# Queries of layer 0 spread over 109 groups of their pass instead of 100, with VectorE's rounds written out

## The chip, the cores and the metric

The kernel runs on one core of one Trainium2 chip. The metric is device time in microseconds (us) from launch to end, the median of several runs. Engines are named as in the profile: PE is TensorE's multiplications and PEld its weight loads, DVE is VectorE, ACT is ScalarE, POOL is GpSimd, SP is SyncE.

## What is computed

The reference is a graph network of two layers over N = 3125 nodes with D = 256 features and 53125 edges sorted by destination. Layer 0 adds a SAGE network of two convolutions and an attention with 8 heads of 32 features each to x; an expert layer follows, and then layer 1, which this change doesn't touch. The two parts of layer 0 that matter here, cut to their core:

```
def _sage_conv(x, edge_index, w_l, w_r, b):
    nbr_sum = segment_sum(x[src], dst, num_segments=n)
    deg = segment_sum(ones, dst, num_segments=n)
    return nbr_sum / max(deg, 1) @ w_l.T + x @ w_r.T + b
# the attention, per head; qn, kn normalized, i, j, d over 32, e over 33 (a one and the values)
kv_mod = einsum('bhni,bhnj,bhne->bhije', kn, kn, vN)
kv     = einsum('bhnd,bhne->bhde', kn, vN)
y = A*einsum('bhni,bhnj,bhije->bhne', qn, qn, kv_mod) + scale**2*Bc*einsum('bhnd,bhde->bhne', qn, kv) + scale**4*Cc*vsum
y_norm, y = y[..., :1], y[..., 1:]
out = (y / y_norm) @ Wproj.T + bproj
```

So the sum over keys is made once for each head (a matrix of 577 rows of features, of pairs, single ones and a one, by 33 columns), and each query's row of 577 features is multiplied by it.

## The kernel before, in words

The nodes lie in T = 25 tiles of P = 128 (the last has 53). The function `build` makes the stages one after the other, each with a barrier at its end. The change is in the stage `sage2_and_queries` (line 1108): the second SAGE convolution's sum over neighbours, and beside it the attention's queries. It calls `sage` (line 756), which `sage1_and_keys` (line 1007), the pass before with the keys beside it, calls too.

**The sum over neighbours.** Edges are listed in groups. A group belongs to one tile of destinations and has GROUP = 4 gathers of 128 rows of 256 floats. Eight groups (Q) are a round. GpSimd issues the four gathers of a group (line 808) into a ring of SAGE_RING = 4 groups, so for group n it waits until group n - 4 has been added. VectorE then has three sums for the group (lines 825, 829, 835): four blocks to two, two to one, and this one to its tile in `agg`. The tile's number is loaded from the list into a register. SyncE loads the list of gathers half a round at a time, as the `added` semaphore lets it (`half_lists`, line 727). A register loaded from `c.loops` holds the number of rounds after the first; it is at least FLOOR - 1 = 13.

**The queries.** There are 25 tiles of 8 heads (H0), 200 steps. ScalarE copies the tile's queries to `qf_vals` (lines 872, 873), and the head itself to `qf_feat` (`lin`, line 878). VectorE multiplies each head with shifted copies of itself (`quad`, line 884), 544 of the 577 features. TensorE turns the features (five transposes, line 1136), ScalarE copies them from PSUM (lines 1170, 1171), and TensorE multiplies them with the keys' matrix (five products, line 1144). `qf_feat` has four places (SLOTS), so VectorE's head w waits for TensorE's transposes of head w - 4. For the first head of a tile it waits too for ScalarE's copy of the tile, which comes in ScalarE's order behind the last head of the tile before. On TensorE the order is: transposes of a head, then products of the head before. A tile's last two products come one after the other. When a tile's eight heads are multiplied, VectorE divides by the norm (`dve_end`, lines 1180 and 1182). `ps_y` has two places: TensorE begins tile i when tile i - 2 has been divided.

**Who sets the order.** Each engine's order is written out by hand. VectorE's is the one of the change. In `body` a head's product stands behind the group's first sum (`extra(0)`) and another behind the second (`extra(2)`), so each group carries two heads of its tile, four groups make a tile, and 25 tiles take 100 groups. The last groups carry none. The division of a tile follows the third sum of the second group of the next tile. `loops` (line 769) writes round 0, a loop of 10 rounds, rounds 11 and 12, and a loop for the rest. TensorE and ScalarE have their own loop over the tiles (`beside_loops`), which knows nothing of the groups; only semaphores tie them to VectorE. The stage after, `layer0_join` (line 1222 ff.), loads its weights behind the barrier and multiplies `agg` and the queries.

Of the kernel before, what the change touches and what calls it, by code (L numbers as in the profile page):

```python
# [28 lines left out]
T = -(-N // P)  # L29
# [5 lines left out]
Q = 8  # L35
# [6 lines left out]
FLOOR = 14  # L42
MAX_ITERS = -(-(E + 3 * T) // ITER) + 1
# [31 lines left out]
def tile(buf, k):  # L75

    return buf[:, bass.ds(k, 1), :].rearrange("p a f -> p (a f)")


def settle(eng, c):  # L80

    eng.sem_inc(c.settled, 1)
# [620 lines left out]
H0, HD = 8, 32  # L703
# [23 lines left out]
def half_lists(sp, c, g, idx, tno, got, listed, freed):  # L727

    n = sp.value_load(c.loops[0:1, 0:1], min_val=FLOOR - 1, max_val=MAX_ITERS)

    def body(i, first):
        for b in range(2):
            if not first:
                sp.wait_ge(freed, i * Q + (b - 1) * (Q // 2))
                settle(sp, c)
            sp.dma_start(idx[:, b, :], g.slots[:, bass.ds(i * ITER + b * HALF, HALF)]).then_inc(got[b], 16)
            if b == 0:
                sp.dma_start(tno[:, bass.ds((i % RING) * Q, Q)], g.tiles[:, bass.ds(i * Q, Q)]).then_inc(listed, 16)

    body(0, True)  # L740
    with sp.Fori(0, n) as j:
        body(j + 1, False)


def whole_lists(eng, c, step):

    n = eng.value_load(c.loops[0:1, 0:1], min_val=FLOOR - 1, max_val=MAX_ITERS)
    for q in range(Q):
        step(0, q, lambda lag: q >= lag)
    with eng.Fori(0, n) as j:  # L750
        for q in range(Q):
            step(j + 1, q, lambda lag: True)
    return n + 1


def sage(nc, s, c, name, table, total, g, pre, beside):

    got = [s(f"{name}_got{b}") for b in range(2)]
    gathered = [s(f"{name}_gathered{q}") for q in range(Q)]
    listed, paired, halved, added = (s(f"{name}_{w}") for w in ("listed", "paired", "halved", "added"))  # L760
    with ExitStack() as x:
        rows_ = x.enter_context(nc.sbuf_tensor(name + "_rows", [P, SAGE_RING, GROUP, D], F32))
        idx = x.enter_context(nc.sbuf_tensor(name + "_idx", [P, 2, HALF], I32))
        tno = x.enter_context(nc.sbuf_tensor(name + "_tno", [1, RING * Q], I32))
        block = x.enter_context(nc.Block())

        made = lambda i, q: i * Q + q + 1

        def loops(eng, body):

            n = eng.value_load(c.loops[0:1, 0:1], min_val=FLOOR - 1, max_val=MAX_ITERS)
            for q in range(Q):
                body(0, q, q // 4, True)
            with eng.Fori(0, T // 2 - 2) as j:
                for q in range(Q):
                    body(j + 1, q, j * 2 + 2 + q // 4, False)
            for q in range(Q):
                body(T // 2 - 1, q, T - 3 + q // 4, False)
            for q in range(Q):
                body(T // 2, q, T - 1 if q < 4 else None, False)  # L780
            with eng.Fori(T // 2, n) as j:
                for q in range(Q):
                    body(j + 1, q, None, False, False)

        def beside_loops(eng, body):
            with eng.Fori(0, T // 2 - 1) as j:
                for side in range(2):
                    for u in range(2 * H0):
                        body(j * 2 + side, u, side)
            for i in range(T - 3, T):  # L790
                for u in range(2 * H0):
                    body(i, u, i % 2)

        @block.sync
        def _(sp):
            half_lists(sp, c, g, idx, tno, got, listed, added)

        @block.gpsimd
        def _(pool):
            def step(i, q, on):  # L800
                if on(SAGE_RING):
                    pool.wait_ge(added, made(i, q) - SAGE_RING)
                if q % 4 == 0:
                    pool.wait_ge(got[q // 4], i * 16 + 16)
                settle(pool, c)
                for u in range(GROUP):
                    k = (q % 4) * GROUP + u
                    nc.gpsimd.indirect_dma_start(rows_[:, q % SAGE_RING, u, :], None, table,  # L808
                                                 bass.IndirectOffsetOnAxis(ap=idx[:, q // 4, k:k + 1], axis=0)).then_inc(gathered[q], 16)
            whole_lists(pool, c, step)  # L810

        @block.vector
        def _(ve):
            v = nc.vector
            pre["dve"](ve)

            def body(i, q, t, first, ends=True):
                extra = (lambda u: beside["dve"](ve, t, (q % 4) * 4 + u, q // 4)) if t is not None else (lambda u: None)
                if q == 0:
                    ve.wait_ge(listed, i * 16 + 16)  # L820
                    settle(ve, c)
                to = tile(total, ve.value_load(tno[0:1, bass.ds((i % RING) * Q + q, 1)], min_val=0, max_val=T))
                a = rows_[:, q % SAGE_RING, :, :]
                ve.wait_ge(gathered[q], i * (16 * GROUP) + 16 * GROUP)
                v.tensor_tensor(a[:, 0:2, :], a[:, 0:2, :], a[:, 2:4, :], ALU.add).then_inc(paired, 1)  # L825
                extra(0)
                extra(1)
                ve.wait_ge(paired, made(i, q))
                v.tensor_tensor(a[:, 0, :], a[:, 0, :], a[:, 1, :], ALU.add).then_inc(halved, 1)
                extra(2)  # L830
                extra(3)
                ve.wait_ge(halved, made(i, q))
                if not (first and q == 0):
                    ve.wait_ge(added, made(i, q) - 1)
                v.tensor_tensor(to, to, a[:, 0, :], ALU.add).then_inc(added, 1)
                if "dve_end" in beside and ends and q % 4 == 1 and not (first and q < 4):
                    beside["dve_end"](ve, i * 2 + q // 4 - 1, 1 - q // 4)
            loops(ve, body)

        @block.tensor  # L840
        def _(pe):
            pre["pe"](pe)
            beside_loops(pe, lambda t, u, side: beside["pe"](pe, t, u, side))

        @block.scalar
        def _(ac):
            pre["act"](ac)
            beside_loops(ac, lambda t, u, side: beside["act"](ac, t, u))
# [158 lines left out]
def sage1_and_keys(nc, s, c, g):  # L1007


    with ExitStack() as x:  # L1010
# [63 lines left out]
        def dve_beside(ve, i, u, side):  # L1074
# [4 lines left out]
            elif not last_one(i):  # L1079
# [4 lines left out]

        made0 = s.known["kf_features"]
        sage(nc, s, c, "sage1", g.table_x, g.agg, g, dict(dve=dve_pre, pe=pe_pre, act=act_pre),
             dict(dve=dve_beside, pe=pe_beside, act=act_beside))
        with nc.Block() as block:
# [19 lines left out]
def sage2_and_queries(nc, s, c, g):  # L1108


    with ExitStack() as x:
# [65 lines left out]
        def dve_end(ve, i, side):  # L1177
# [5 lines left out]
                                    bcast(inv[:], HD), ALU.mult).then_inc(taken, 1)  # L1183

        sage(nc, s, c, "sage2", g.table_y, g.agg, g, dict(dve=dve_pre, pe=pe_pre, act=act_pre),
             dict(dve=dve_beside, dve_end=dve_end, pe=pe_beside, act=act_beside))


def sage1_finish(nc, s, c, g):
# [1072 lines left out]
def build(nc, io, out):  # L2262
# [22 lines left out]
    with ExitStack() as x:  # L2285
# [21 lines left out]
        with head, ExitStack() as y:  # L2307
            sb = lambda n, sh: y.enter_context(nc.sbuf_tensor(n, sh, F32))
            g.own, g.qk, g.agg = sb("own", [P, T, D]), sb("qk", [P, T, 2 * D]), sb("agg", [P, T + 1, D])
            g.mix, g.mix_w = sb("mix", [P, H0 * NB, HD + 1]), sb("mix_w", [P, H0 * NB])  # L2310
            s.close()
            sage1_and_keys(nc, s, c, g)
            sage1_finish(nc, s, c, g)
            s.close()
            sage2_and_queries(nc, s, c, g)
            s.close()
            layer0_join(nc, s, c, g)
# [94 lines left out]
```

## Time and profile before

| what | us |
|---|---|
| median of 3 runs | 4449.49 |
| lowest and highest | 4444.69, 4450.95 |
| the profiled execution's own time | 4442.55 |
| its span, first to last instruction | 4440.7 |
| TensorE busy, share of the span | 2613.3, 59% |
| VectorE busy | 2202.6, 50% |
| ScalarE busy | 1061.2, 24% |
| GpSimd busy | 2411.5, 54% |

The busy shares are means over the whole kernel, whose stages have different limits. What a change in one stage is worth is read from that stage's rows. The profile's busy time of TensorE is that of pipelined instructions with modelled ends. A row of the view in order of time has the start in us, the length in us, engine and line, the operation with its output and inputs, a count, and in brackets the idle time before it with what ended it.

### The profile page before, as it was taken

The numbers are of one execution on the slowest core, as the hardware profiler recorded it, in microseconds if no ns is written. First come the engines' busy times: TensorE is split into PE (matmuls) and PEld (weight loads), VectorE is DVE, ScalarE is ACT, GpSimd is POOL, SyncE is SP. The second block draws the span as 40 slices with busy tenths as digits, with TensorE's granted clock in tenths as the row PEclk, the third lists the DMA queues.
The fourth block names the chain that finished last, engine by engine and source line by source line (L and its number), as shares of the span: only waits on it lengthen the run. The fifth ranks groups of instructions, "written<-read, shape, count | busy, mean of one in ns | idle before, by whom it ended". The sixth has DMA issues, their size and how long they took to land. (4 is left out here: it accounts for less than half of the span.)

```text
span 4440.7 us, 61291 instructions
## 1 busy us (share of the span) xinstructions
PE 2613.3 (59%) x12706; PEld 2230.2 (50%) x12706; DVE 2202.6 (50%) x8788; ACT 1061.2 (24%) x3826; POOL 2411.5 (54%) x2443
## 2 busy tenths in 40 slices
PE   0148888239999981718992354653425555532683
PEld 0036666229999981718992243533313343322583
DVE  3457667434444443421225467677447676672122
ACT  0001111002222220101111243443314444430231
POOL 2557777747666664041111577677447777733223
PEclk9566666575555555859996675565667767665897
DMA  7533333323322333014462222222223333321544
GB/s 186 105 82 99 100 99 98 103 59 92 82 82 81 78 88 72 0 58 154 135 204 87 40 56 49 45 55 52 43 61 97 100 98 100 98 44 46 144 129 138
DMA packets 256631, 392.60 MB, mean 88 GB/s; under 512 B 94092, under 2 KB 172962, under 8 KB 256512
## 3 DMA queue, kind: packets, MB, share of 16 engines
q0 software_dynamic: 104928, 271.85, 24.0%
q1 hardware_dynamic: 88714, 73.40, 5.7%
q10 hardware_dynamic: 62870, 46.17, 4.1%
q14 instruction: 94, 0.77, 0.1%
q8 instruction: 25, 0.41, 0.0%
HBM read 331.09 MB, written 60.12 MB: 88 GB/s over the span
## 5 line engine op out<-in xcount | busy, mean ns | idle before, releaser
L2161 PE MATMUL g_ps<-g_scaled,ident 128*128 128x132 f32 (+1 forms) x1920 | 608.8, 487 | 687.1 <-ACT g_scaled L2147 687.1
L2161 PEld LDWEIGHTS g_ps<-g_scaled,ident 128*128 128x128 f32 x1920 | 450.7, 288 | 860.9 <-ACT g_scaled L2147 603.4
L808 POOL DMA_INDIRECT sage_rows<-table_y,sage_idx x480 | 492.2, 1025 | 254.0 <-issue 138.6
L2071 POOL DMA_INDIRECT g_rows<-table_g,g_idx x480 | 510.8, 1064 | 184.0 <-issue 145.9
L2071 POOL DMA_INDIRECT g_rows<-table_l,g_idx x480 | 482.3, 1005 | 197.6 <-issue 140.8
L808 POOL DMA_INDIRECT sage_rows<-table_x,sage_idx x480 | 488.2, 1017 | 175.0 <-issue 132.2
L2147 ACT ACTIVATE g_scaled<-g_rows,g_weight 128x66 f32<-128x66 f32 (+1 forms) x1920 | 535.1, 361 | 0.2
L1144 PEld LDWEIGHTS qf_y<-mix,qf_featT 128*128 128x128 f32 (+1 forms) x2000 | 448.2, 333 | 0.0
L1144 PE MATMUL qf_y<-mix,qf_featT 128*128 128x33 f32 (+1 forms) x2000 | 435.2, 390 | 0.0
L2088 DVE CUSTOM_DVE_ANT_0 g_junk<-g_mix,g_att 128x67 f32<-128x67 f32 (+1 forms) x1920 | 387.0, 257 | 0.4 <-issue 0.2
L2099 DVE TENSOR_TENSOR g_mix<-g_rows,xr 128x536 f32<-128x536 f32 (+1 forms) x240 | 236.1, 984 | 297.0 <-DMA g_rows<-table_g,g_idx 160.7
L1496 POOL DMA_INDIRECT home<-e_out,e_aim x112 | 107.6, 961 | 481.2 <-DVE e_out L1614 477.2
L1059 PE MATMUL kf_m<-pj_v,kf_feat 128*128 128x33 f32 (+1 forms) x2000 | 310.5, 323 | 84.5 <-DVE kf_feat L884 79.3
L1059 PEld LDWEIGHTS kf_m<-pj_v,kf_feat 128*128 128x128 f32 (+1 forms) x2000 | 305.5, 247 | 103.8 <-DVE kf_feat L884 86.7
L1524 PE MATMUL e_ps_h<-e_xT,e_wi 128*128 128x128 f32 x2720 | 328.1, 278 | 23.1 <-DMA e_bias_in<-in_L_ffn_b_dram 17.7
L1524 PEld LDWEIGHTS e_ps_h<-e_xT,e_wi 128*128 128x128 f32 x2720 | 322.8, 194 | 36.4 <-DMA e_bias_in<-in_L_ffn_b_dram 20.9
L825 DVE TENSOR_TENSOR sage_rows<-sage_rows 128x512 f32<-128x512 f32 x240 | 166.0, 692 | 300.6 <-DMA sage_rows<-table_x,sage_idx 208.7
L884 DVE TENSOR_TENSOR qf_feat<-qf_vals 128x544 f32<-128x544 f32 x200 | 144.5, 723 | 325.0 <-ACT qf_vals L873 266.9
L1136 PE MATMUL qf_t<-ident,qf_feat 128*128 128x128 f32 (+1 forms) x1000 | 261.3, 427 | 47.8 <-DVE qf_feat L884 46.7
L1136 PEld LDWEIGHTS qf_t<-ident,qf_feat 128*128 128x128 f32 (+1 forms) x1000 | 219.2, 253 | 57.4 <-DVE qf_feat L884 34.4
L2139 ACT ACTIVATE g_weight<-g_logits 128x10 f32<-128x10 f32 x240 | 50.6, 211 | 802.1 <-DVE g_logits L2120 802.1
L1170 ACT COPY qf_featT<-qf_t 128x512 f32<-128x512 f32 x200 | 117.2, 586 | 464.4 <-PE qf_t L1136 464.4
(485 smaller groups left out, 3867.0 us busy)
## 6 DMA issues: line engine op xcount, KB each, us to landing
e_wi<-in_L_ffn_w_dram SPq DMA_DIRECT2D x52, 512.0 KB, 4.6
e_xin<-sorted ACTq DMA_DIRECT2D x116, 129.0 KB, 2.3
e_wo<-in_L_ffn_w_dram SPq DMA_DIRECT2D x26, 512.0 KB, 4.3
e_wi<-in_L_ffn_W_dram SPq DMA_DIRECT2D x17, 512.0 KB
e_wo<-in_L_ffn_W_dram SPq DMA_DIRECT2D x17, 512.0 KB
sorted<-clear_zero ACTq DMA_DIRECT2D x1, 8448.0 KB
sage_rows<-table_x,sage_idx POOLq DMA_INDIRECT x480
sage_rows<-table_y,sage_idx POOLq DMA_INDIRECT x480, 2.8
```

Source lines behind the costliest of these rows:

```text
L808: nc.gpsimd.indirect_dma_start(rows_[:, q % SAGE_RING, u, :], None, table, bass.IndirectOffsetOnAxis(ap=idx[:, q // 4, k:k + 1], axis=0)). ...
L825: v.tensor_tensor(a[:, 0:2, :], a[:, 0:2, :], a[:, 2:4, :], ALU.add).then_inc(paired, 1)
L884: nc.vector.tensor_tensor(feat[:, h % SLOTS, 0:QUAD].rearrange("p (s i) -> p s i", i=HD), own, other, ALU.mult).then_inc(made, 1)
L1059: last = nc.tensor.matmul(m[0:w, col:col + HD + 1], feat[:, h % SLOTS, f:f + w], pj.v1[:, side, h * (HD + 1):(h + 1) * (HD + 1)], start=Fa ...
L1136: last = nc.tensor.transpose(out, feat[:, h % SLOTS, f:f + w], c.ident[:])
L1144: last = nc.tensor.matmul(ps_y[side][:, h * (HD + 1):(h + 1) * (HD + 1)], featT[0:w, h % 2, b * P:(b + 1) * P], g.mix[0:w, h * NB + b, :], ...
L1524: last = nc.tensor.matmul(o, wi[m][:, k, b, hb * P:(hb + 1) * P], xT[:, k, b * P:(b + 1) * P], start=(b == 0), stop=(b == 1))
L2071: nc.gpsimd.indirect_dma_start(rows_[:, q, u, :], None, table, bass.IndirectOffsetOnAxis(ap=idx[:, q // 4, k:k + 1], axis=0)).then_inc(gat ...
L2088: last = v.tensor_tensor_reduce(junk[:, k % 2, u * GAT_HEADS + h, :], mix[:, k % 4, u, a], att[:, a], 1.0, 0.0, ALU.mult, ALU.add, logits[ ...
L2099: v.tensor_tensor(mix[:, q % 4, :, :], rows_[:, q, :, :], nxr[:, bass.ds(t, 1), :].to_broadcast([P, GROUP, F]), ALU.max).then_inc(mixed, 1)
L2147: last = nc.scalar.activation(scaled[:, k % 2, u, h * (C + 2):(h + 1) * (C + 2)], rows_[:, k, u, h * (C + 3):h * (C + 3) + C + 2], ACT.Cop ...
L2161: last = nc.tensor.matmul(ps[k % BANKS][:, 0:W], c.ident[:], scaled[:, k % 2, u, :], start=(u == 0), stop=(u == GROUP - 1))
```

## The change

`sage` gets a switch, `spread`, which only `sage2_and_queries` sets. With it, VectorE's heads are counted in one row of 200 and spread over SPREAD = 14 x 8 - 3 = 109 groups. `heads_at(n)` tells which heads group n carries: one or two of them, which can belong to two tiles. The first of them stands behind the group's first sum and the second behind its second, as before. The division of a tile is written two groups behind the group with its last head. `spread_loops` writes all FLOOR = 14 first rounds group by group, 112 groups with constant numbers, and leaves a loop for the rounds behind. GpSimd's, SyncE's, TensorE's and ScalarE's code stays as it is, and so does the first pass.

```diff
+SPREAD = FLOOR * Q - 3
+
+def heads_at(n):
+    first = lambda m: -(-m * T * H0 // SPREAD)
+    return range(first(n), min(first(n + 1), T * H0))
+
-def sage(nc, s, c, name, table, total, g, pre, beside):
+def sage(nc, s, c, name, table, total, g, pre, beside, spread=False):
...
+        def spread_loops(eng, body):
+            n = eng.value_load(c.loops[0:1, 0:1], min_val=FLOOR - 1, max_val=MAX_ITERS)
+            for i in range(FLOOR):
+                for q in range(Q):
+                    body(i, q, i * Q + q, i == 0)
+            with eng.Fori(FLOOR - 1, n) as j:
+                for q in range(Q):
+                    body(j + 1, q, None, False)
...
             def body(i, q, t, first, ends=True):
-                extra = (lambda u: beside["dve"](ve, t, (q % 4) * 4 + u, q // 4)) if t is not None else (lambda u: None)
+                if spread:
+                    heads = heads_at(t) if t is not None else ()
+                    extra = lambda u: [beside["dve"](ve, w // H0, 2 * (w % H0), 0) for w in heads if (w - heads[0]) * 2 == u]
+                else:
+                    extra = (lambda u: beside["dve"](ve, t, (q % 4) * 4 + u, q // 4)) if t is not None else (lambda u: None)
...
-                if "dve_end" in beside and ends and q % 4 == 1 and not (first and q < 4):
-                    beside["dve_end"](ve, i * 2 + q // 4 - 1, 1 - q // 4)
-            loops(ve, body)
+                if spread and t is not None:
+                    for w in heads_at(t - 2):
+                        if w >= 0 and w % H0 == H0 - 1:
+                            beside["dve_end"](ve, w // H0, w // H0 % 2)
+            (spread_loops if spread else loops)(ve, body)
...
         sage(nc, s, c, "sage2", g.table_y, g.agg, g, dict(dve=dve_pre, pe=pe_pre, act=act_pre),
-             dict(dve=dve_beside, dve_end=dve_end, pe=pe_beside, act=act_beside))
+             dict(dve=dve_beside, dve_end=dve_end, pe=pe_beside, act=act_beside), spread=True)
```

## Rows read from the trace of the kernel before

**Rows 1.** The second pass's gathers by their tile, with first and last start.

```profile
L808 POOL DMA_INDIRECT sage_rows<-table_y,sage_idx x480: 942/946/1462, 992.1 to 1729.3; - x160
```

**Rows 2.** Busy by stretch: PE, PEld, DVE, ACT, POOL, clock, DMA share, GB/s.

```profile
1000.00:1654.00 654.00, 627.27 (x3000) 618.03 (x3000) 279.80 (x552) 186.88 (x647) 428.19 (x414) 0.50 0.31 84
1654.00:1737.00 83.00, 0.08 (x1) 0.00 (x0) 28.51 (x56) 0.00 (x0) 57.94 (x61) 0.50 0.44 97
```

**Rows 3.** Costliest groups from 996 to 1655 us: busy and mean, then idle before.

```profile
L1144 PE MATMUL qf_y<-mix,qf_featT 128*128 128x33 f32 (+1 forms) x2000 | 435.2, 390 | 0.0
...
L1136 PE MATMUL qf_t<-ident,qf_feat 128*128 128x128 f32 (+1 forms) x1000 | 261.3, 427 | 47.8 <-DVE qf_feat L884 46.7 <-issue 1.1
```

**Rows 4.** Instructions in order of time, TensorE, the first transposes of two tiles.

```profile
1026.28 1.31 PE L1136 MATMUL qf_t<-ident,qf_feat 128*128 128x128 f32 x5
...
1052.43 1.31 PE L1136 MATMUL qf_t<-ident,qf_feat 128*128 128x128 f32 x5
```

**Rows 5.** Waits from 996 to 1655 us: us in total, times, longest us.

```profile
DVE qf_feat L884 <- ACT qf_vals L873: 266.9, 24, 12.1
...
POOL sage_rows L808 <- DVE agg L835: 106.1, 27, 5.2
...
PE qf_t L1136 <- DVE qf_feat L884: 46.7, 25, 21.2
...
DVE sage_rows L825 <- issue: 13.1, 32, 0.7
DVE qf_inv L1180 <- PE qf_y L1144: 10.5, 1, 10.5
```

**Rows 6.** In order of time, VectorE, a tile's border.

```profile
1456.46 0.69 DVE L825 TENSOR_TENSOR sage_rows<-sage_rows 128x512 f32<-128x512 f32 x1 [0.66 <-issue]
1468.51 0.72 DVE L884 TENSOR_TENSOR qf_feat<-qf_vals 128x544 f32<-128x544 f32 x1 [11.36 <-ACT qf_vals L873]
1469.15 0.42 DVE L829 TENSOR_TENSOR sage_rows<-sage_rows 128x256 f32<-128x256 f32 x1
1469.48 0.72 DVE L884 TENSOR_TENSOR qf_feat<-qf_vals 128x544 f32<-128x544 f32 x1
1470.12 0.42 DVE L835 TENSOR_TENSOR agg<-agg,sage_rows 128x256 f32 x1
```

**Rows 7.** In order of time, TensorE, the same border.

```profile
1470.99 1.31 PE L1136 MATMUL qf_t<-ident,qf_feat 128*128 128x128 f32 x5
1473.38 1.30 PE L1136 MATMUL qf_t<-ident,qf_feat 128*128 128x128 f32 x5 [1.07 <-DVE qf_feat L884]
```

**Rows 8.** In order of time, ScalarE, the same border.

```profile
1473.05 0.23 ACT L878 COPY qf_feat<-qf_vals 128x32 f32<-128x32 f32 x1
```

**Rows 9.** In order of time, GpSimd, late in the first part.

```profile
1549.88 1.20 POOL L808 DMA_INDIRECT sage_rows<-table_y,sage_idx  x1 [5.11 <-DVE agg L835]
...
1569.95 0.94 POOL L808 DMA_INDIRECT sage_rows<-table_y,sage_idx  x1 [0.30 <-issue]
1575.87 1.24 POOL L808 DMA_INDIRECT sage_rows<-table_y,sage_idx  x1 [4.98 <-DVE agg L835]
...
1628.05 1.24 POOL L808 DMA_INDIRECT sage_rows<-table_y,sage_idx  x1 [5.12 <-DVE agg L835]
```

**Rows 10.** In order of time, VectorE, groups 7 and 8 of the pass.

```profile
1037.41 0.69 DVE L825 TENSOR_TENSOR sage_rows<-sage_rows 128x512 f32<-128x512 f32 x1 [3.59 <-DMA sage_rows<-table_y,sage_idx]
...
1044.16 0.69 DVE L825 TENSOR_TENSOR sage_rows<-sage_rows 128x512 f32<-128x512 f32 x1 [4.12 <-DMA sage_rows<-table_y,sage_idx]
1049.95 0.73 DVE L884 TENSOR_TENSOR qf_feat<-qf_vals 128x544 f32<-128x544 f32 x1 [5.09 <-ACT qf_vals L873]
```

**Rows 11.** In order of time, TensorE, the last transposes of tile 1.

```profile
1047.21 1.31 PE L1136 MATMUL qf_t<-ident,qf_feat 128*128 128x128 f32 x5
```

**Rows 12.** The page's third part: one queue of instruction code.

```profile
q14 instruction: 94, 0.77, 0.1%
```

**Rows 13.** In order of time, VectorE, the pass's last sum.

```profile
1736.48 0.42 DVE L835 TENSOR_TENSOR agg<-agg,sage_rows 128x256 f32 x1
```

## The prediction

> **What bounds the kernel now.** The stage is found first: the gathers of the table of layer 0's second pass run from 992.1 to 1729.3 us [rows 1], so the second SAGE pass with the queries beside it takes 745 of 4440.7 us of span. Then the busy time of each engine by stretch [rows 2]. It has two parts. From 1000 to 1654 us TensorE is busy 627 of 654 us (96%) while GpSimd has 414 gathers in 428 us. From 1654 to 1737 us TensorE does nothing, and 61 gathers with the VectorE sums behind them fill 83 us. The costliest groups [rows 3] say what TensorE does: 1000 transposes and 2000 products, five and ten per head and tile, 200 heads and tiles in all. The times of TensorE [rows 4] give the period: the first transpose of a tile starts at 1026.28 and of the next at 1052.43, so a tile takes **26.15 us**. 25 of these are 653.8 us, which is the first part: 1000.1 to 1654. So TensorE sets the first part, and GpSimd's gathers the second.
>
> The waits [rows 5] confirm it. VectorE stands 266.9 us in 24 waits before the first product of a tile (until ScalarE has copied the tile's values). GpSimd stands 106.1 us in 27 waits for VectorE's sum, because its ring has four groups. TensorE stands 46.7 us in 25 waits, 21.2 of them before its first work; the other 24 are 1.06 us each, one a tile.
>
> The numbers of one tile, VectorE's first [rows 6]: its first sum of the group starts at 1456.46, then it stands 11.36 us and makes the first head's features at 1468.51; the group's last sum ends at 1470.54 and frees a ring place. TensorE needs that first head at 1470.99 and the second at 1473.38 [rows 7]. That second start, 1.06 us late each tile, comes right behind ScalarE's linear copy of 1473.05 (0.23 us long) [rows 8], although the trace names VectorE, whose second product was over at 1470.20. So this wait is not VectorE's to shorten or lengthen within some 3 us. GpSimd [rows 9]: it starts at 1549.88 after 5.11 us idle, has 16 gathers up to 1570.89, and starts again at 1575.87: 21.0 us of 26 for four groups, 5.25 us a group with its short gaps.
>
> **The change part by part.**
>
> *Where the heads lie.* Before, each of the first 100 groups carries two heads; groups 100 to 119 carry none. There are 120 groups: 480 gathers [rows 1] at four each, 15 rounds, so the register holds 14 and all 14 written rounds run, then one in the loop. After, head w lies in group floor(w x 109/200): 91 groups carry two and 18 carry one. The last head (199) moves from group 99 to group 108. Products, copies, transposes and multiplications stay the same in number and order.
>
> *The first part.* TensorE's work is the same 25 x 26.15 us as long as it is never kept waiting longer. A tile now goes with 4.36 groups. GpSimd needs 4.36 x 5.25 = 22.9 us for them, against 26.15: its idle time falls from about 5 to 3 us a tile, and it still comes to its ring's end. VectorE is busy 279.8 us of 654 [rows 2]; nine more groups of sums at 0.69 + 0.42 + 0.42 = 1.53 us [rows 6] are 14 us, under its 266.9 us of standing [rows 5]. So I take **0** for the nine groups that now run under TensorE. That cover is gone only if a group takes over 26.15 / 4.36 = 6.0 us.
>
> *The tile's border inside a group.* The first head of a tile can now be the second one of its group, or alone. Then the sums of this group (0.42) and the first of the next (0.69) come between the tile's first and second heads. From 1468.51 that puts the second head's features at about 1471.1, done at 1471.8, and TensorE takes it at 1473.38 [rows 6, 7]: hidden, 1.6 us to spare. Price 0; if all of the slack and more went, up to one more wait of 1.06 us in each of 24 tiles, 25 us; nothing can be won, as ScalarE's copy ends that wait.
>
> *Early tiles.* The ring isn't the limit there, the landing of rows is. Group 8's first sum starts at 1044.16 after a wait for its DMA [rows 10]. Before, it carries heads 16 and 17; now 15 and 16. So head 15, the last of its tile, is made at 1044.8 to 1045.5 instead of around 1038.7, and TensorE wants it at 1047.21 [rows 11]: 1.7 us to spare. Head 16 comes at 1049.95 as before, since ScalarE releases it. Later borders have more, as 4.36 groups at 5.25 us gain 3.3 us a tile on TensorE. Price 0, upper end about 3 us once.
>
> *The end of a tile.* The division by the norm now follows two groups behind the group of the tile's last head, as before. Between them lie three to five heads instead of four. VectorE waits there only for the last tile (10.5 us in its one wait in rows 5), and it will again, now at group 110 instead of 101. Behind it stand this group's followers only, and GpSimd has four groups of room: 0.
>
> *VectorE's rounds written out.* The loops' returns and the registers for addresses and counts go; more code is fetched. All code of the program came in 94 packets of 8 KB on one queue [rows 12] and fewer on another. VectorE's longest stop by "issue" ahead of a group is 0.7 us [rows 5]. Estimate, from those two rows: 20 more fetches at 0.7 us are 14 us as upper end; they would fall on an engine that stands 11.4 us a tile, so I take 0. The lower end is 0 too: VectorE does not set either part. SyncE's lists are asked for by the same counts, one group ahead of GpSimd's need; no queue gets or loses an instruction.
>
> *The second part.* This is the term. In the last tile VectorE adds the border group and GpSimd starts four groups further: now at 1628.05 with group 100 [rows 9]. From there it runs without a stop to its last start at 1729.3, 79 steps of 1.282 us. Afterwards the border group of the last tile is 104 (heads 191 and 192), so GpSimd starts there with group 108: **8 groups, 32 gathers, are gone from what is left**. The border one tile earlier is group 100 (head 184), so GpSimd has had its four groups and stands full at that moment. The gathers that go are quiet ones: 57.94 us / 61 [rows 2] + 0.30 [rows 9] = 1.25 us; 32 x 1.25 = **40.1 us**. Head 192 is the second of its group, so a sum and a product fewer lie between its release and the freed place, 1469.15 to 1470.12 in rows 6: **1.0 us** more. The last gather then starts at 1688, the last sum ends 7.6 us behind it [rows 1, 13], at 1696 instead of 1736.9. The join stage starts at the barrier behind it and moves with it.
>
> Sum: 0 + 0 + 0 + 0 - 41 = **-41 us**. The profiled execution took 4442.55 us, of which 1.85 lie around its span; it would come to 4401.5. The median of the runs is 4449.49, 6.9 us above the profiled one, so I forecast **4408.5 us**.
>
> **A rule against the row.** TensorE's granted clock is 0.50, the level of 1.2 GHz, in the whole stage [rows 2], though the engine is busy 96% of it. The Trainium skill, "TensorE: Matmul & The Clock Gate", section "What's actually happening", says that sustained activity releases the throttle and the array then has 2.4 GHz. The trace disagrees, and as the stream of TensorE isn't touched, the sum stays with the row.
>
> **The rivals.**
>
> *Slower: gathers that don't keep up.* Place: GpSimd between VectorE's instructions. If a group takes longer than 6.0 us while heads run in nearly all groups, gathers bind the whole pass and VectorE, waiting for rows, starves TensorE. The last gather then starts at 992.1 + 119.75 p; with p = 6.16 that is 1729.3, as now, so from there the change loses. The early spacing of first sums, 1037.41 to 1044.16 = 6.75 us [rows 10], would give 1800 and **+71 us, 4520**. For it: gathers beside bursts of VectorE are longer, 1.20 us at 1549.88 against 0.94 at 1569.95 [rows 9]. Against it: GpSimd itself goes on at 5.25 in those bursts and idles 24 times. 3%. The Trainium skill, "SBUF — State Buffer", section "Who interferes with whom", holds that a VectorE instruction with two SBUF inputs contends with a GpSimd instruction that reads SBUF. Worked out from rows, VectorE has 8 x 0.72 + 4 x 1.53 = 11.9 us of such instructions a tile; were GpSimd shut out for all of it, 16 gathers would need 20.0 + 11.9 = 31.9 us. The rows show 21.0, so at most about 1 us a tile is lost.
>
> *Part of it given back to TensorE.* The border inside a group or the written code costs one more 1.06 us wait a tile: 24 x 1.06 = 25, net -16, **4434**. For it: slacks of only 1.6 and 1.7 us; against it: VectorE comes 11 us early. 7%.
>
> *Nothing comes:* the gathers of the quiet part are replaced by idle ones, as when TensorE ends as much later as groups are saved (1.7 us a tile). 4449. 2%.
>
> *Faster by far:* VectorE's new order lets TensorE into its level of 2.4 GHz; its 654 us fall under GpSimd's 120 x 5.25 = 630, the last sum ends near 1628, -109 us, 4340. Nothing in the rows speaks for it. 1%.
>
> **How the numbers follow.** My forecast has 87%, the rivals 3, 7, 2 and 1. A measurement here tells 0.2%, 9 us, from no change. Faster by over that: 87 + 6 + 1 = 94%; within: 3%; slower: 3%. The forecast's own width: 32 gathers at 1.25 or at 1.28 us, early tiles up to +3, run-to-run 3 each way (4444.7 to 4451), and code fetches up to +14 at their bound; with a little of the second rival this gives 4397 to 4424.
>
> **What would show it.** In the profile after: TensorE's last product again near 1654 and 26.15 us from tile to tile; some 29 instead of 61 gathers behind it; GpSimd's waits for VectorE's sum down from 106 to about 60 us; VectorE's wait of 10.5 us now followed by nine groups; the pass's last sum near 1696. The forecast is wrong if TensorE ends after 1658, if first sums wait for rows inside later tiles, or if the stages behind move by more than the pass does.

## The result, and the profile after

Four runs of the changed kernel have a median of 4416.6 us (4402.95 to 4422.3), four of the kernel before beside them 4447.2 (4444.7 to 4450.95). The ratio is 0.9926, 95% interval 0.9901 to 0.9951: about 31 us less. The profiled execution is the shortest of the four, 4402.95 us with a span of 4401.1, and the forecast for it was 4401.5; that for the median was 4408.5, 8 us under the measured one. That the single execution came so near is partly chance, as the stages show.

The gathers of four passes date the stages. Lengths from first to last start of gathers, and the stretches between them, in us, all from each tile's view. The two short stretches left out moved by -1.2 (ahead of the first pass) and +0.3 us (between the attention layers), which makes -39.6 in all:

| | before | after | difference |
|---|---|---|---|
| first pass with the keys | 644.7 | 645.5 | +0.8 |
| **second pass with the queries** | 737.2 | 695.3 | **-41.9** |
| join, expert layer, projections | 769.4 | 771.5 | +2.1 |
| first attention layer of layer 1 | 648.6 | 635.1 | -13.5 |
| **second attention layer** | 655.6 | 669.4 | **+13.8** |
| from its last gather to the end | 508.1 | 508.1 | 0 |

The pass did what was forecast. Two stages that the change doesn't touch moved too, by nearly the same amount in opposite directions, and both need an account.

The pass first: its gathers by their tile and, in the next fence, the busy time by stretch (PE, PEld, DVE, ACT, POOL, then granted clock), as in [rows 1, 2].

```profile
L827 POOL DMA_INDIRECT sage_rows<-table_y,sage_idx x480: 942/946/1501, 991.7 to 1687.0; - x160
```

```profile
1000.00:1654.00 654.00, 627.15 (x3000) 617.82 (x2999) 293.50 (x579) 186.77 (x647) 452.94 (x448) 0.50 0.34 90
1654.00:1696.00 42.00, 0.00 (x0) 0.00 (x0) 14.34 (x29) 0.00 (x0) 26.35 (x27) 0.50 0.47 88
```

TensorE has the same 627 us in the same 654. Beside it now lie 448 gathers instead of 414, and behind it 27 instead of 61. The waits from 996 to 1655 us (total, times, longest), against [rows 5]:

```profile
DVE qf_feat L909 <- ACT qf_vals L898: 261.0, 24, 12.5
...
POOL sage_rows L827 <- DVE agg L858: 74.6, 32, 5.7
PE qf_t L1161 <- DVE qf_feat L909: 42.4, 21, 21.1
...
DVE qf_inv L1205 <- PE qf_y L1169: 7.9, 1, 7.9
```

TensorE's transposes wait no longer than before: 42.4 us for features, and 47.7 with its stops by issue against 47.8 in [rows 3]. GpSimd waits for a ring place 31.5 us less, not 46 less as forecast. VectorE's instructions in order of time, at the last tile's border and the pass's end, against [rows 6, 13]:

```profile
1624.88 0.73 DVE L909 TENSOR_TENSOR qf_feat<-qf_vals 128x544 f32<-128x544 f32 x1 [12.47 <-ACT qf_vals L898]
1625.52 0.42 DVE L858 TENSOR_TENSOR agg<-agg,sage_rows 128x256 f32 x1
1625.86 0.69 DVE L848 TENSOR_TENSOR sage_rows<-sage_rows 128x512 f32<-128x512 f32 x1
1626.46 0.72 DVE L909 TENSOR_TENSOR qf_feat<-qf_vals 128x544 f32<-128x544 f32 x1
...
1653.80 0.21 DVE L1205 RECIPROCAL qf_inv<-qf_y 128x8 f32<-128x8 f32 x1 [7.90 <-PE qf_y L1169]
...
1694.44 0.43 DVE L858 TENSOR_TENSOR agg<-agg,sage_rows 128x256 f32 x1
```

The first head is the group's second, its last sum follows at once, and the next group's first sum lies between two heads of one tile. The last sum ends at 1694.9; the forecast was 1696.

One sign that the prediction named against itself did come, in a small form: first sums wait for rows inside later tiles. From 1060 to 1655 us VectorE stands ten times before L848 for a landing, 16.2 us in all and 3.0 at most, where before it stood once, 1.5 us. It cost nothing, since TensorE's last product starts at 1653.4 us (before 1653.7).

Then the second attention layer. The page's row of one code queue, against [rows 12], and VectorE's waits in this layer, before and after:

```profile
q14 instruction: 156, 1.28, 0.1%
```

```profile
DVE g_mix L2099 <- DMA g_rows<-table_g,g_idx: 157.8, 100, 10.5
...
DVE g_mix L2099 <- issue: 7.8, 19, 1.1
```

```profile
DVE g_mix L2124 <- DMA g_rows<-table_g,g_idx: 110.9, 69, 10.5
DVE g_mix L2124 <- issue: 64.7, 50, 4.7
```

The queue had 62 more packets of code. VectorE, ahead of the first instruction of a group, waited 57 us more for "issue" and 47 less for its rows, 10 us more together; its waits before L2154 grew by another 3.4. In order of time the stall stands once in eight groups, at the first group of each round from the third to the last: 13 stops by issue of 3.66 to 4.73 us, where the longest before the change is 1.1. The rows are those of the layer's groups 45, 47 and 48, counted from 0, and show one of the stops; the pauses around it are 1.2 to 2.1 us and end with a DMA:

```profile
3479.98 1.25 DVE L2124 TENSOR_TENSOR g_mix<-g_rows,xr 128x1048 f32<-128x1048 f32 x1 [1.18 <-DMA g_rows<-table_g,g_idx]
...
3491.97 1.25 DVE L2124 TENSOR_TENSOR g_mix<-g_rows,xr 128x1048 f32<-128x1048 f32 x1 [2.10 <-DMA g_rows<-table_g,g_idx]
...
3499.82 1.25 DVE L2124 TENSOR_TENSOR g_mix<-g_rows,xr 128x1048 f32<-128x1048 f32 x1 [3.69 <-issue]
```

After a stop the next rows have already landed, so that the groups behind it wait less (0.37 us for group 25, behind the stop of group 24), and what is left is about 1 us a stop. This layer's VectorE code is a loop over rounds, which the change does not edit. It only moves it: of VectorE's instructions in program order, 946 more stand ahead of it (7512 instead of 6566).

### The profile page after: what moved, and what is told of

It reads as the page before. It is cut to its first block and busy times, and to the rows that moved or that the text cites. A ratio compares the mean times of both kernels' runs of the same rounds, so it can differ in the third digit from the quotient of the medians.

```text
span 4401.1 us, 61010 instructions
## 1 busy us (share of the span) xinstructions
PE 2607.6 (59%) x12706; PEld 2225.3 (51%) x12706; DVE 2204.4 (50%) x8788; ACT 1062.0 (24%) x3826; POOL 2418.0 (55%) x2443
## 3 DMA queue, kind: packets, MB, share of 16 engines
q14 instruction: 156, 1.28, 0.1%
## 5 line engine op out<-in xcount | busy, mean ns | idle before, releaser
L2096 POOL DMA_INDIRECT g_rows<-table_g,g_idx x480 | 524.8, 1093 | 184.3 <-issue 145.6
L848 DVE TENSOR_TENSOR sage_rows<-sage_rows 128x512 f32<-128x512 f32 x240 | 165.9, 691 | 286.0 <-DMA sage_rows<-table_x,sage_idx 208.7
L1161 PE MATMUL qf_t<-ident,qf_feat 128*128 128x128 f32 (+1 forms) x1000 | 261.4, 427 | 47.7 <-DVE qf_feat L909 42.4
```

The source lines that it names most:

```text
L1161: last = nc.tensor.transpose(out, feat[:, h % SLOTS, f:f + w], c.ident[:])
L2096: nc.gpsimd.indirect_dma_start(rows_[:, q, u, :], None, table, bass.IndirectOffsetOnAxis(ap=idx[:, q // 4, k:k + 1], axis=0)).then_inc(gat ...
```

## The experiments

**1. The change again.**

> The changed kernel once more, to size the gain against the scatter of its runs. My account (TensorE binds the pass to 1654, eight groups of gathers leave the tail): ratio 0.991, some 40 us less than before. If VectorE's written-out rounds or the borders inside groups now and then starve TensorE, some of its runs are 10 to 20 us longer, and the profile shows TensorE's last product after 1658.

Ratio 0.9946 (0.9932 to 0.9959), median 4415.2 against 4439.7; pass 695.1 us, second attention layer 670.2, first 633.9. TensorE's last product starts at 1651.6. The pass holds its gain, and the second layer its loss. The median gain is 25 to 31 us in the two series, not 41.

**2. Written-out rounds alone.**

```diff
-SPREAD = FLOOR * Q - 3
+SPREAD = 100
```

> Rounds written out, but two heads in each of 100 groups as before. My account: no change (0 to 2 us), since VectorE sets neither part; last gather near 1729. If the loops' cost was part of the gain, it is faster by 5 us or more; if the fetching of the longer code costs, it is slower by up to 14 us.

1.0038 (1.0024 to 1.0051): 15.6 us slower by medians. The pass took 737.1 us, as before, so neither my "no change" nor a cost in the pass was right. The loss stands in the second attention layer: 670.8 us instead of 655.6.

**3 and 4. Other numbers of groups.** The same line with 105, and with 112. With 112 the last tile's division can't follow two groups behind, so it is put behind all rounds:

```diff
-SPREAD = FLOOR * Q - 3
+SPREAD = FLOOR * Q
...
             (spread_loops if spread else loops)(ve, body)
+            if spread:
+                beside["dve_end"](ve, T - 1, (T - 1) % 2)
```

> Rounds written out, heads over 105 groups. The last tile's border lies in group 100 instead of 96, as second head: my account gives four groups at 5.0 us and 1.0 us, 21 us less than before, last gather near 1708. A gain from anything but the number of groups would stay at 40 or fall to 0.

> Heads over 112 groups, the last tile's division behind all groups. The last tile's border moves to group 107, first head: 11 groups, 55 us less than before and 14 us less than the change; last gather near 1674, TensorE's last product still near 1654. If GpSimd's pace binds (4.48 groups a tile at over 5.84 us), TensorE ends later and the gain stops at 40 or falls.

The pass's gathers with 105 groups, then with 112:

```profile
L827 POOL DMA_INDIRECT sage_rows<-table_y,sage_idx x480: 942/947/1501, 990.7 to 1706.1; - x160
```

```profile
L827 POOL DMA_INDIRECT sage_rows<-table_y,sage_idx x480: 942/946/1498, 993.8 to 1674.2; - x160
```

The pass takes 715.4 and 680.4 us: 21.8 and 56.8 less than before, forecast 21 and 55. TensorE's last product with 112 starts at 1655.3. So the term of the sum (groups moved under TensorE, 5.0 us each) holds at three sizes. The whole kernel took 0.9985 (0.9972 to 0.9999) and 0.9900 (0.9884 to 0.9915), by medians 14 and 16 us short of it; the second attention layer took 671.3 and 670.5 us.

**5 and 6. The place of the later code.** Idle semaphore increments, one instruction each, move all of VectorE's code behind them. In the change, one in each of 78 groups of the pass (946 + 78 = 1024); in the kernel before, five in each of ten groups:

```diff
                 v.tensor_tensor(a[:, 0:2, :], a[:, 0:2, :], a[:, 2:4, :], ALU.add).then_inc(paired, 1)
+                if spread and t is not None and 0 < t <= 78:
+                    settle(ve, c)
                 extra(0)
```

```diff
+                if name == "sage2" and isinstance(i, int) and i >= T // 2 - 1 and (i, q) <= (T // 2, 1):
+                    for _ in range(5):
+                        settle(ve, c)
                 extra(0)
```

> The change with 78 idle semaphore increments, one in each of VectorE's groups 1 to 78 of the pass, so that all VectorE code behind the pass lies 1024 instructions further on than before, a whole number of 8 KB blocks, instead of 946. Theory A (the place of the second attention layer's loop against the blocks costs 14 us): that layer's gathers last 656 us again instead of 670, the queue's packets fall from 156 to about 105, and the time is 12 to 16 us under the change. Theory B (the longer code itself, or chance, costs): nothing comes back.

> The kernel before with 50 idle increments in the written rounds of its pass, five in each of groups 88 to 97, which puts the later loops where the change has them against the blocks (946 is 7 blocks of 128 and 50). Theory A: the second attention layer's gathers last 670 instead of 656 us, some 50 more packets of code, and the kernel is 12 to 16 us slower than before. Theory B: no difference beyond the increments, under 3 us.

With 78 increments the change is at 0.9904 (0.9890 to 0.9918), 43 us less than before by medians: the pass's gain, undiminished. The layer's gathers and VectorE's waits by issue ahead of its groups:

```profile
L2098 POOL DMA_INDIRECT g_rows<-table_g,g_idx x480: 942/949/2012, 3224.9 to 3881.5; - x160
```

```profile
DVE g_mix L2126 <- issue: 8.2, 20, 1.1
```

656.6 us, 8.2 us of issue, and the queue's packets fell from 156 to 102. The kernel before with 50 increments is at 1.0026 (1.0015 to 1.0037), layer 672.4 us, 149 packets. Theory A, that the place of the layer's loop makes the cost, stands from both sides.

**7. 112 groups and 50 increments**, the edits of 4 and 5 together, with 50 in place of 78.

> Heads over 112 groups, the last division behind all groups, and 50 idle increments, which put the loops of both attention layers into three blocks each. Theory A: second layer 656 us, first one at most as long as before; 69 us less than before, near 0.9845. Theory B: as without the increments, 0.990.

0.9870 (0.9856 to 0.9885), median 4387.5 against 4447.5: 60 us less, where I expected 69. The second layer took 654.4 us. The first took 645.7, no longer than before but with 52 packets of code in it as before. I had expected its loop in three blocks.

**8. Less work for TensorE.** Three of the five products per head are left out (the queries' result lacks them):

```diff
-            for b, (f, w) in enumerate(BLOCKS):
+            for b, (f, w) in enumerate(BLOCKS[0:2]):
...
-                                        g.mix[0:w, h * NB + b, :], start=(b == 0), stop=(b == NB - 1))
+                                        g.mix[0:w, h * NB + b, :], start=(b == 0), stop=(b == 1))
```

> The change with two of the five products per head: three fifths of each query's product with the keys' matrix are left out, so the queries' result is not the reference's. If TensorE binds the first part, its heads take 3 x 0.43 = 1.3 us less, and the pass becomes GpSimd's: last gather near 992 + 119.75 x 5.25 = 1621 instead of 1687. If gathers already bound it, the last gather stays near 1687.

```profile
1000.00:1621.00 621.00, 410.76 (x1800) 377.06 (x1800) 306.18 (x604) 186.89 (x647) 477.74 (x470) 0.50 0.38 100
```

The pass's last gather starts at 1626.2 instead of 1687.0, TensorE is busy 411 of 621 us, and GpSimd has 470 gathers there almost without a stop (4.9 us of waits for VectorE's sums). So TensorE bounds the first part of the pass, and GpSimd's own floor is about 632 us. Its 4354.3 us are a single run.

**9. Five instructions.** The kernel before, with five increments in group 88 alone.

```diff
+                if name == "sage2" and isinstance(i, int) and (i, q) == (T // 2 - 1, 0):
+                    for _ in range(5):
+                        settle(ve, c)
                 extra(0)
```

> The kernel before with only 5 idle increments, in group 88. The eight layouts so far fit one rule: both layers' VectorE loop is 326 instructions long, blocks hold 128, and a loop is cheap when it lies in three blocks and dear when it touches four; with some 19 instructions ahead of the counted ones the second layer's loop begins at place 57 of a block and may begin at 58 at most. Five more put it over: second layer 670 us and some 65 packets of code in it instead of 656 and 5, 10 to 15 us slower. If the shift has to be large, or the written-out rounds themselves cost, nothing changes (under 1 us).

1.0039 (1.0025 to 1.0053): 14.6 us slower by medians, from five idle instructions 1700 us ahead of where the time is lost. VectorE's waits by issue in the second layer, at 7.8 us before:

```profile
DVE g_mix L2102 <- issue: 82.2, 58, 5.9
```

**10. 112 groups and 40 increments.**

> Heads over 112 groups with 40 increments instead of 50: by the same rule the first layer's loop then begins at place 50 of a block and the second's at 19, so both lie in three. First layer 42 packets instead of 52, second 5; time as with 50 increments or up to 3 us less (three rounds at 1 us), near 0.9865. If the rule is wrong for the first layer, its packets stay at 52.

0.9866 (0.9850 to 0.9881), median 4382.9 against 4445.5, the fastest version measured that computes the whole result, though not to be told from 7. The second layer took 655.7 us with 5 packets. The first kept 52 packets: there my rule failed.

**11. Rounds written out, 100 groups, 78 increments.**

> Rounds written out, two heads in each of 100 groups, and 78 idle increments, so that the later loops lie as before. If the place of the loops is the whole cost of the written-out code, the kernel takes what it took before: within 3 us, last gather of the pass 737 us after the first. If the longer code costs by itself, it stays 5 to 15 us slower.

0.9997 (0.9988 to 1.0006). Pass 737.1 us, second layer 655.2. Code written out costs nothing by itself; where it leaves the later loop does.

Together, for the second layer: the place in a block of 128 at which its loop of 326 instructions begins, counted in VectorE's program order, the packets of the code queue during its gathers, and their length.

| kernel | place | packets | layer, us |
|---|---|---|---|
| 10 | 0 | 5 | 655.7 |
| 7 | 10 | 5 | 654.4 |
| before, 5, 11 | 38 | 5 | 655.6, 656.6, 655.2 |
| 9 | 43 | 70 | 672.8 |
| the change, 1 to 4 and 8 | 88 | 69 | 669.4 to 671.6 |
| 6 | 88 | 69 | 672.4 |

Packet by packet, the change has five in each of the rounds 3 to 15 and the kernel before has none there: 13 returns of the loop, 13 stops, 65 packets. At the places 0, 10 and 38 the loop is not fetched again; at 43 and 88 it is, at 1.1 to 1.3 us a return net. 384 - 326 = 58, so the step between 38 and 43 would be that from three blocks to four if 16 to 20 instructions stand ahead of the counted ones. That is a reading of the table and not shown: these instructions I didn't see, and no place beyond 88 was tried.

The Trainium skill, "Runtime: NRT & Kernel Launch", section "Instruction fetch mechanics", says that fetching ahead goes in sequence and that a taken branch whose target is outside the current two pages needs a DMA before the engine goes on. The trace agrees in kind: 13 stops by issue of 3.66 to 4.73 us where a round begins anew. The Trainium skill gives in the same section 16 KiB to a block of 256 instructions, so 64 bytes to each; by that figure the packets of 8 KB (1.28 MB in 156) hold an estimated 128. Two blocks of 256 do not fit the table. Against 256 the loop begins at 166 in the kernel before and at 171 in 9, and for the step to lie there 16 to 20 unseen instructions are needed; with them the loop of the change, at 88, would still lie within two such blocks, and it is fetched anew. The measurement decides.

## Why the prediction held, and which step missed

- **TensorE binds the first part, 26.15 us a tile.** Held: its work is 627 us in 654 in both, its last product starts at 1653.4, and with three products fewer per head the pass shrank to GpSimd's 632 us.
- **The nine groups under TensorE cost 0, borders inside groups 0.** Held: TensorE's waits for features are 42.4 us (46.7 before). Ten waits of VectorE for rows, 16.2 us, were not foreseen; they lie within its standing.
- **Eight groups leave the second part, 40.1 + 1.0 us** (32 x 1.25 is 40.0). Held: -41.9 us, and -21.8 and -56.8 with 105 and 112 groups.
- **GpSimd's waits for VectorE's sum, 106 to about 60.** 74.6: a size off. It changed nothing in the sum.
- **"VectorE's rounds written out ... so I take 0."** This step missed. I asked what the longer code costs where it runs, and set 14 us there as an upper end. It costs nothing there (experiment 11). It costs 14 us in a stage 1500 us later, because 946 more instructions bring a loop to a place (88 instead of 38) at which it is fetched anew at each return. I counted packets and expected 20 more; there were 62, of which 7 in the pass.
- **From the profiled execution to the median.** The pass's -42 and the second layer's +14 make -28, against -31 and -25 measured. The profiled execution reached -40 only because its first attention layer was 13.5 us shorter, which the last section gives mostly to the clock: that was luck. So was, in part, that the median lies inside the range of 4397 to 4424: its upper end held 14 us for code fetches in the pass, and the loss of that size came elsewhere.

The rivals: a pace of GpSimd that starves TensorE did not come, even at 112 groups. The rival of "part given back" was priced at 16 us net, but by another mechanism than the one found. The clock's rival didn't come: 0.50 throughout the pass.

Two measured stages, the pass and the second attention layer, account for all versions. Experiment 3 is -22 + 16 = -6 (0.9986), 4 is -57 + 15 = -42 (0.9906), 7 is -57 (0.987), 9 is +17 (1.004); each lies within its interval.

## What to carry to other kernels

Where one engine bounds a stage and another finishes alone behind it, spreading the first one's work over more of the second's steps gains the steps moved times their quiet pace, until the second's pace under load meets the first's, as in experiment 8; find both from the rows of one tile. Code that is written out, or any edit that changes an engine's instruction count, moves each later loop of that engine: compare the packets of the code queue by stage and the waits by "issue" there, and try a few idle instructions before calling a small difference a property of the edit. A single profiled execution can hide a loss of one stage behind the luck of another, so difference it stage by stage.

## What the runs showed of the hardware

The first attention layer has two lengths that the code's layout doesn't decide. Between its written-out phases lies a stretch in which VectorE waits once for TensorE. Before, and then after (the same stretch, some 258 us into the layer):

```profile
2756.70:2799.70 43.00, 27.96 (x126) 27.21 (x127) 14.32 (x84) 6.40 (x27) 17.82 (x16) 0.50 0.13 26
```

```profile
2716.50:2759.50 43.00, 24.51 (x153) 22.56 (x154) 22.03 (x140) 13.52 (x59) 26.63 (x25) 0.70 0.18 39
```

The granted clock was 0.50, the level of 1.2 GHz, through the one, and a mean of 0.70, part of it at 2.4 GHz, in the other; VectorE's wait was 21.8 and 12.0 us, which is 9.8 of the 13.5 us. Over 13 profiled executions the five with about 0.70 there have 633.9 to 638.9 us for the layer, and the eight with 0.50 have 644.9 to 648.9; the wait is 11.7 to 12.1 us in the five and 21.5 to 21.8 in the eight. Kernels of one code layout fall on both sides, so this is no effect of the change. That the clock makes the longer wait is read from their going together in all 13, and was not forced by a run. It makes single times scatter by some 10 us. What lets the clock rise in one execution and not in the next stays open: it was not tried.

A smaller part of that layer does follow the code. Its queue had 42 packets in some layouts and 52 in others, against my rule of the place. VectorE's code for it has twelve rounds written out and then a loop of 326 instructions for three, so two returns. Where there are 52, both returns stop by issue; before:

```profile
3079.16 0.72 DVE L2099 TENSOR_TENSOR g_mix<-g_rows,xr 128x536 f32<-128x536 f32 x1 [5.02 <-issue]
```

The second stop is 4.26 us, and the last two rounds have 6 and 5 packets; in the change they have 2 and 0, without a stop. That is five packets a return again. At like clock the layer is then 2 to 3 us longer in the mean (637.7 against 634.3 us at 0.70, 647.3 against 645.7 at 0.50). This loop is fetched anew at the places 31, 41, 69 and 74 and not at 119. Why these places and those of the second layer don't fit one edge stays open.

The pass itself shows TensorE at 0.50 while it is busy 96% of 654 us, in each of the twelve profiled executions that have all five products; with two of them, in experiment 8, it is 0.50 too, at 66% of 621 us.
